# Softmax denominators: copy the row on ScalarE, broadcast it, and take the reciprocal of the broadcast on VectorE

**Profiler page.** How to read it: one execution, slowest core, us unless ns; L and a number is a source line. 1 busy time by engine, 2 the same in 40 slices (tenths; PEclk the granted TensorE clock), 3 DMA queues, 4 the chain that set the end, 5 groups by cost and what they waited for, 6 DMA issues and landing times.

```text
span 4053.0 us, 29953 instructions; the slowest of 8 cores (4035.4 to 4053.0 us)
## 1 busy us (share of the span) xinstructions
PE 2844.6 (70%) x8156; PEld 777.5 (19%) x8156; DVE 1667.2 (41%) x2462; ACT 1074.3 (27%) x1183; POOL 247.4 (6%) x453
## 2 busy tenths in 40 slices
PE   6437827888889888888888889412184784875866
PEld 1113301111111111111111111101031331331322
DVE  0366733323233323323323332146856356346354
ACT  0100054223133223323223233111334134124232
POOL 0000001101011101101101011000000000000000
PEclk9758955666666666666666666655596895986977
DMA  5358701111011111101111111432240540532423
GB/s 195 144 168 232 238 1 53 35 36 47 24 47 47 36 35 47 47 24 47 41 29 47 30 41 42 140 109 73 90 130 22 169 122 27 168 96 68 153 71 102
DMA packets 210311, 331.58 MB, mean 82 GB/s; under 512 B 136113, under 2 KB 136370, under 8 KB 195810
## 3 DMA queue, kind: packets, MB, share of 16 engines
q1 hardware_dynamic: 167122, 226.88, 17.5%
q0 software_dynamic: 43024, 102.79, 9.5%
HBM read 289.68 MB, written 42.01 MB: 82 GB/s over the span
## 4 chain that ended last, share of the span: by engine, by line
PE 51%; DVE 27%; DMA 10%; ACT 6%; issue 4%; DVEq 1%; SPq 0%; ACTq 0%; POOL 0%; POOLq 0%
PE sps L741 12%; PE sps L734 12%; PE avps L778 5%; PE dops L782 5%; PE avps L774 4%; PE bcps L800 3%; DVE drow L792 3%; DVE drow L795 3%; PE dps L1386 3%; DVE gq L1318 2%; DVE vq L1345 2%; DVE gpb L1222 2%; DVE gup L1235 2%; DVE mab L1248 2%; ACT sgb L1230 2%
## 5 line engine op out<-in xcount | busy, mean ns | idle before, releaser
L750 ACT ACTIVATE PT<-sps 128x1024 bf16<-128x1024 f32 x512 | 524.3, 1024 | 466.7 <-PE sps L741 466.6
L734 PE MATMUL sps<-c,onesb 1*128 1x512 bf16 x1024 | 523.7, 612 | 9.5 <-DMA c<-C8h 8.8
L741 PE MATMUL sps<-Qc,Kc 64*128 64x512 bf16 x1024 | 527.8, 617 | 0.0
L1208 PE MATMUL gps<-hA,tg 128*128 128x512 bf16 x1024 | 249.8, 387 | 191.3 <-DMA tu<-ternu 117.5
L795 DVE RECIPROCAL drow<-dops 1x512 f32<-1x512 f32 x32 | 107.1, 3346 | 636.7 <-PE dops L782 636.7
L804 ACT ACTIVATE bcsb<-bcps 128x512 bf16<-128x512 f32 x64 | 38.2, 597 | 910.1 <-PE bcps L800 910.1
L792 DVE RECIPROCAL drow<-avps 1x512 f32<-1x512 f32 x32 | 107.3, 3352 | 418.1 <-PE avps L774 418.1
L800 PE MATMUL bcps<-drow,onecf 1*128 1x512 f32 x128 | 108.9, 944 | 238.5 <-DVE drow L792 119.4
L778 PE MATMUL avps<-PT,Vc 128*64 128x512 bf16 x512 | 242.9, 475 | 21.1 <-ACT PT L750 21.1
L1212 PE MATMUL ups<-hA,tu 128*128 128x512 bf16 x1024 | 244.7, 382 | 0.0
L1331 PE MATMUL dps<-gq,td 128*128 128x512 bf16 x256 | 129.3, 609 | 160.9 <-DVE gq L1318 160.9
(11 more groups left out here) (171 smaller groups left out, 2708.0 us busy)
## 6 DMA issues: line engine op xcount, KB each, us to landing
tg<-terng SPq DMA_DIRECT2D x128, 256.0 KB, 2.7
tu<-ternu SPq DMA_DIRECT2D x128, 256.0 KB, 3.0
td<-ternd POOLq DMA_DIRECT2D x32, 1024.0 KB, 6.1
wmb<-wmod SPq DMA_DIRECT2D x8, 2048.0 KB, 9.1
xs<-xT SPq DMA_DIRECT2D x16, 1024.0 KB, 5.5
mb<-wgT SPq DMA_DIRECT2D x8, 2048.0 KB, 10.5
mb<-wuT SPq DMA_DIRECT2D x8, 2048.0 KB, 9.8
mb<-wdT SPq DMA_DIRECT2D x8, 2048.0 KB, 9.8
```

Source lines behind the costliest of these rows:

```text
L734: p.inc(TE.matmul(sps[sp][:, n2 * 512:(n2 + 1) * 512], onesb[0:1, :], cb[0:1, cs:cs + 512], start=True, stop=False), eT)
L741: p.inc(TE.matmul(sps[sp][:, n2 * 512:(n2 + 1) * 512], lhsT, Qc[bp:bp + 64, q0:q0 + 512], start=False, stop=True, tile_position=(bp, 0)), eT)
L750: p.inc(S.activation(PT[hb][:, kt * 1024:(kt + 1) * 1024], sps[sp], AF.Exp, scale=0.125), eS)
L1208: p.inc(TE.matmul(gps[pb], tgc[buf][:, d * 128:(d + 1) * 128], hA[:, d * T + ts0: d * T + ts0 + 512], start=(d == 0), stop=(d == NDC - 1)) ...
```

**Old kernel.**

| what | value |
|---|---|
| time, median of 3 (lowest, highest) | 4059.22 us (4058.05, 4064.93) |
| the profiled execution, its own time | 4054.56 us |
| its span, slowest of 8 cores | 4053.0 us (cores 4035.4 to 4053.0) |
| PE busy, share of the span | 2844.6 us, 70% |
| DVE busy | 1667.2 us, 41% |
| ACT busy | 1074.3 us, 27% |
| mean granted TensorE clock of the cores | 0.69 to 0.693 |

**Task.**

```python
mod = (_silu(L0_c) @ L0_wmod).reshape(L0_c.shape[0], 6, 1, -1)   # sa, ca, ga, sb, cb, gb
...
h = _layernorm(x, axis=-1) * (1 + ca) + sa
x = x + ga * _L0_attn_ref(h, L0_attn_W_qkv)
h = _layernorm(x, axis=-1) * (1 + cb) + sb
x = x + gb * _L0_ffn_ref(h, L0_ffn_w_gate, L0_ffn_w_up, L0_ffn_w_down)
...
# _L0_attn_ref
scores = jnp.einsum('bhnd,bhmd->bhnm', q, kk) * scale
A = jax.nn.softmax(scores, axis=-1)
out = jnp.einsum('bhnm,bhmd->bhnd', A, v)
```

**Modification.** Before, VectorE took the reciprocal of the one-row denominators (`drow`), TensorE broadcast it, and ScalarE copied the broadcast to SBUF as bf16. After, ScalarE copies the denominators as they are to `drow`, TensorE broadcasts them, and VectorE takes the reciprocal of the 128x512 broadcast, straight from PSUM to bf16 in SBUF. The waits follow the engines; the new `drow_read` keeps the copy from overwriting `drow` before the broadcast matmul ahead of it has read it.

```diff
--- before.py
+++ after.py
@@ -706,7 +706,8 @@
         pt_avdone = [0, 0]
         av_evac_tok = [0, 0]
         do_read_tok = 0
-        bc_read_tok_s = 0
+        bc_read_tok = 0
+        drow_read = 0
 
         p.wait(TE, "T", eV, tok_v)
         p.wait(TE, "T", eV, tok_qk_v)
@@ -766,7 +767,7 @@
                     p.wait(TE, "T", eS, tok_exp_all)
                     p.wait(TE, "T", eV, av_evac_tok[avb])
                     if par == 1:
-                        p.wait(TE, "T", eV, do_read_tok)
+                        p.wait(TE, "T", eS, do_read_tok)
                     for kt in range(NTC):
                         rhs = PT[hb][:, kt * 1024 + gg * 512: kt * 1024 + (gg + 1) * 512]
                         base = kt * 1040 + c * 130
@@ -786,27 +787,30 @@
                         pt_avdone[hb] = tok_av
                     if half == 1 and gg == 1:
                         c8tok[h] = p.cnt[eT]
-                    p.wait(V, "V", eT, tok_av)
+                    p.wait(S, "S", eT, tok_av)
+                    p.wait(S, "S", eT, drow_read)
+                    p.wait(S, "S", eS)
                     if par == 0:
-                        p.wait(V, "V", eV)
-                        p.inc(V.reciprocal(drow, avps[avb][64:65, :]), eV)
+                        p.inc(S.activation(drow, avps[avb][64:65, :], AF.Copy), eS)
                     else:
-                        p.wait(V, "V", eV)
-                        p.inc(V.reciprocal(drow, dops[0:1, :]), eV)
-                        do_read_tok = p.cnt[eV]
-                    tok_dr = p.cnt[eV]
-                    p.wait(TE, "T", eV, tok_dr)
-                    p.wait(TE, "T", eS, bc_read_tok_s)
+                        p.inc(S.activation(drow, dops[0:1, :], AF.Copy), eS)
+                        do_read_tok = p.cnt[eS]
+                    tok_dr = p.cnt[eS]
+                    p.wait(TE, "T", eS, tok_dr)
+                    p.wait(TE, "T", eV, bc_read_tok)
                     p.inc(TE.matmul(bcps[:], onecf, drow, start=True, stop=True), eT)
                     tok_bc = p.cnt[eT]
-                    p.wait(S, "S", eT, tok_bc)
-                    p.wait(S, "S", eS)
-                    p.inc(S.activation(bcsb, bcps[:], AF.Copy), eS)
-                    bc_read_tok_s = p.cnt[eS]
+                    p.wait(V, "V", eT, tok_bc)
+                    p.wait(V, "V", eV)
+                    with nc.allow_low_precision(
+                            reason="fp32 reciprocal, single RNE round to bf16;"
+                                   " identical to prior fp32-recip+copy"):
+                        p.inc(V.reciprocal(bcsb, bcps[:]), eV)
+                    bc_read_tok = p.cnt[eV]
+                    drow_read = tok_bc
                     dst = hA[bp:bp + 64, c * T + gq * 512: c * T + (gq + 1) * 512]
                     srcav = avps[avb][0:64, :] if par == 0 else avps[avb][64:128, :]
                     bcs = bcsb[0:64, :] if par == 0 else bcsb[64:128, :]
-                    p.wait(V, "V", eS, bc_read_tok_s)
                     p.wait(V, "V", eV)
                     p.inc(V.tensor_tensor(dst, srcav, bcs, ALU.mult), eV)
                     av_evac_tok[avb] = p.cnt[eV]
```

**After the run.** The kernel now needs 6.6% less time.

| | before | after |
|---|---|---|
| time, median (lowest to highest), 8 runs each | 4060.86 us (4051.37 to 4073.08) | 3791.14 us (3782.86 to 3804.91) |
| ratio, 95% interval | | 0.9339 (0.9319 to 0.9359) |
| span of the profiled execution, slowest core | 4053.0 us | 3794.2 us |
| mean granted clock of the cores | 0.69 to 0.693 | 0.696 to 0.704 |

The kernel is 268 us (4060.86 x 0.0661) faster, and the two profiled spans lie 258.8 us apart.

The account below looks back on a forecast made before the run. Inside each head half everything waits for TensorE, which stands still behind each value group. Shorter waits 176 us plus clock 70 us make 246 us: 4059 - 246 = 3813 us, range 3775 to 3885 us.

Parts of the forecast that it names:

- second term: Granted clock behind TensorE's wait: a shorter gap keeps it up, speeding broadcasts and second-group matmuls, 70 us.
- The wait: TensorE's gap before each of 64 broadcast matmuls falls from 3.67 to 0.92 us, saving 176 us.
- The reciprocal behind the broadcast: VectorE's reciprocal moves behind the broadcast matmul; nothing on TensorE needs it soon, so no cost was counted.
- The clock: Per pair of value groups, 0.9 us back on the broadcast and 1.4 us on matmuls; 74 us, counted as 70.
- The way to slower: Denser stream makes the chip withhold the high clock from all values matmuls: 235 us lost, about 4118 us; slower 0.02.

**Why the prediction was right, and what its second term had wrong.**

The main cause of the 268 us is TensorE's wait behind each of the 64 value groups, 3.7 us before and 1.0 us after: it gives 174.6 us itself, and its shortness lets the granted clock stay high for another 84 us on the slowest core, 97 us by the medians of the eight cores. With the row copy made five times, so that the wait was 3.7 us again and everything else as changed, the kernel took 4066.57 us against 4065.75 before.

- **The wait** was forecast as 0.92 us, worth 176 us, from the length of another ScalarE copy and the hand-over times. It measured 1.00 us (0.59 us of copy and 0.41 around it), worth 174.6. The Trainium skill, "ScalarE: Activation LUTs", What ACT_TABLE_LOAD costs, gives for an ACTIVATE with immediate scale and bias on a 128-row tile 186 ns + 0.833 ns per element; by that, an estimate of 613 ns for 512 elements. The traces here have 587 and 590 ns for the one-row copies, within 5% of it.
- **The reciprocal behind the broadcast costs nothing that shows**, as forecast: 128 rows take 3358 ns where one took 3346 to 3352, and they run beside the second group or the scores. Of TensorE's waits in the attention stage only the one for the last exponential grew, from 42.5 to 45.8 us in all.
- **The clock** was forecast as 70 us and gave 84 on the slowest core, so the sum was 246 where the spans differ by 258.8 and the times by 268. The forecast read one odd head and took it for all 32 halves: 0.9 us on the first broadcast, 1.4 us on the second group, 74 us, rounded down to 70 with a reason that points upward (second broadcasts gain too). The first broadcasts gave 22.8 us where 29 was counted, since in even heads they had been faster already, and the second ones 14. The second groups are where the step failed: it was assumed that the shorter gap keeps the clock up, for 1.4 us in each, 45 us. In odd heads it did not: the clock fell in all 16 halves, only a little later, and their second groups gave 3.9 us of 22. In even heads the clock fell in 3 of 16 halves, and they gave 22.2. Why the same 1.0 us brings the fall in one kind of head and mostly not in the other is open. What filled the place was not in the sum: scores that start while the clock is still high, 14.8 us, and first groups, 6.6 us. That the total came near is in part luck, by terms that offset each other.
- **How much the clock had to give** was shown by filling the wait with other matmuls: 124 us in the kernel before, with its wait as long as ever (3943.7 us timed), of which the change took 84. Filling the 1.0 us wait that is left in the changed kernel gave 42.7 us more in the slowest cores' traces, 32 by the medians of the cores (3758.65 us timed, 38 less than the change alone by the ratios). Only then did the clock stay at 1.00 through every second group.
- **The way to slower**, a high clock withheld from all values matmuls in a denser stream, did not happen: their means went from 475, 435 and 524 ns to 469, 431 and 459. What comes nearest is a clock of 0.81 for 58 us of the stage on the slowest core, with a stage 13 us longer than the median, 11 of them in the four halves that had this clock; the fullest stream of all, the changed kernel with its waits filled, had no such stretch on any core.
- **Which engine copies** matters little: with the copy on VectorE the ratio to before was 0.9384, against 0.9339 with it on ScalarE. The order, cheap copy first and reciprocal behind the broadcast, is the change's substance.

**What to carry to other kernels.**

When an in-order engine stands still behind a slow step, put there only what the next instruction needs (here a 0.59 us copy) and move the slow step (3.35 us, and no dearer for 128 rows than for one) behind the hand-over, where other work covers it. Price a TensorE wait twice: its own length, and the matmuls behind it that run at 1.2 GHz; here the second was about half the first. Independent matmuls in a wait that must stay are a quick way to measure that second price, and each part should be checked by kind of iteration, since the second groups of even heads won back 22.2 us and those of odd heads 3.9. Look at more cores than the slowest one: here it had lost 11 us of its own to a clock of 0.81.

**What the runs showed of the hardware that was not expected.**

- A wait of only 1.0 us, followed by a 1.09 us broadcast matmul of one row, came before a fall of the granted clock in all 16 odd halves (0.60 over 4 us in the one shown) and in 3 of 16 even ones. With the wait filled by 4 matmuls it stayed at 1.00 in all 32; with a wait of 3.7 us filled but for 0.76 us it fell in 8 of the 16 odd halves. In the half shown the fall comes after the second group has begun, so a row that reads "slow matmul" is not beside what caused it.
- In the changed kernel two cores were granted a clock of 0.81 for 58 and 55 us of the attention stage (two more cores of the same die in an earlier stage). Neither the kernel before nor the changed kernel with filled waits showed it on any core; the kernel before with filled waits showed it on the four cores of that die, ahead of the attention stage. Its cause is open.
- The reciprocal's time did not depend on the number of rows or on the output type (3346 ns for 1x512 to float32, 3358 for 128x512 to bf16), and the same 512 elements took 679 to 685 ns as a VectorE copy.
- Scores run mostly at 1.2 GHz in every kernel here (mean granted clock over them 0.50 before, 0.51 after), also with filled waits (0.53; 989 us of scores in place of 1028), although TensorE is busy throughout; why their matmuls, of one and of 64 rows, do not raise the clock was not tested.
